# Attention and FFN on eight cores: FFN products as pairs of 64-row tiles, TensorE's order chosen by array mode

### What is the reference?

```
xn = layernorm(x)                      # x: 2 x 8192 x 1024
# attention: seen as 4 x 2048 tokens, 16 heads of 64, one shared K and V of 64
q = (xn @ Wc_down) @ Wq_up             # 1024 -> 512 -> 1024
k, v = (xn @ Wc_down) @ Wkv_up         # 1024 -> 512 -> 64 + 64
s = (causal softmax(q k^T / 8) v) @ Wc_proj
# FFN, hidden 3072, integer weights / 127
h = silu(xn @ Wg^T) * (xn @ Wu^T)
g = silu(h @ Wd^T)
out = x + s * g
```

### What does the change do?

The FFN's gate and up products (and likewise two token tiles of down) are computed together as pairs of 64-row matmuls. In the first phase the low row half accumulates into one bank and the high half into the other; in the second the halves exchange banks, after a wait for the first phase's end. So both kinds of matmul, scores and FFN, use 64-row tiles ("half" mode), and products with V, projections, queries, K, V and transposes use 128 rows ("full" mode). The planner now holds a mode and charges 95 ns when it changes. In half mode it takes a score when a buffer is free, then FFN, and leaves for full mode when the products with V (and other work) in stock come to 1150 ns and ScalarE is planned to be busy for 1200 ns more; in full mode it goes on with V and other work, and returns for a score when ScalarE has less than 350 ns left. Scores are emitted singly, always with two buffers; banks 4, 5 and 7 stay with the other work, and an FFN pair takes two of them. K and V products are planned in smaller pieces. After the last score unit, gate and up go back to the full form.

```diff
-PE_WORK = 1191e3
-SPARE = 40e3
-KEEP = 5
+SHORT = 5
+SWITCH = 95.0
+STORED = 1150.0
+AHEAD = 1200.0
+MARGIN = 350.0
...
+    def pe(step, cost, after=(), sem=None, name=None, mode="full"):
+
+        if mode != p.mode:
+            p.T["tensor"] += SWITCH
+            p.mode = mode
         return p.step("tensor", step, cost, after, sem, 1, name)
...
+    def bank_t():
+
+        if wanted[0] is not None and len(free_banks) < 3 and not brief() and wanted[0]() <= now() + 500.0:
+            return INF
+        return any_bank()
+
+    def brief():
+        return nu < NU and units[nu][0] < SHORT
...
+    def two_t():
+        ts = sorted(ready(*f) for f in free_banks.values())
+        return ts[1] if len(ts) > 1 else INF
+
+    def parted(job):
+
+        return p.at[("phase",) + job].t + 250.0
...
+                bu, fr2 = take(("up", n))
+                for ph in range(2):
+                    if ph:
+                        yield lambda: parted(("gu2", n))
+                    for k2 in range(DK // 2):
+                        end = ph and k2 == DK // 2 - 1
+                        up = pe(("gu2", n, ph, k2), 2 * mm_cost(512),
+                                [gu_tok[n]] + own_f_tok[b] + fr + fr2 if ph + k2 == 0 else [],
+                                f"fill{bu}" if end else "phase" if k2 == DK // 2 - 1 else None,
+                                name=("up", n) if end else ("phase", "gu2", n), mode="half")
...
+        full = [(at_v, "v"), (at_w, "w")]
+        half = [(at_s, "s")] + ([] if lazy_full else [(at_l, "l")])
+        if lazy_full:
+            full.append((at_l, "l"))
+        pick = None
+        if p.mode == "half":
+            stored = stock * 240.0 + (450.0 if at_w <= t0 else 0.0)
+            if at_s <= t0:
+                pick = "s"
+            elif stored >= STORED and (act_left >= AHEAD or nu == NU):
+                pick = "v" if at_v <= t0 else "w"
+            elif blocked and at_v <= t0 and act_left < 600.0:
+                pick = "v"
+            elif short and at_w <= t0:
+                pick = "w"
+            elif not lazy_full and at_l <= t0:
+                pick = "l"
+        else:
+            if at_s <= t0 and act_left < MARGIN:
+                pick = "s"
+            elif at_v <= t0 and (stock > 1 or not at_w <= t0):
+                pick = "v"
+            elif at_w <= t0:
+                pick = "w"
...
+            elif kind == "gu2":
+                n, ph, k2 = step[1:]
+                s, bg, bu = n % WR, p.bank["gate", n], p.bank["up", n]
...
+                if ph == 1 and k2 == 0:
+                    pe.wait_ge(*at("phase", "gu2", n))
+                low, high = (bu, bg) if ph else (bg, bu)
+                for k in (2 * k2, 2 * k2 + 1):
+                    opens, ends = ph == 0 and k == 0, ph == 1 and k == DK - 1
+                    m_low = eng.matmul(bank(low), wgu[0:64, s, ph, k, :], own_f[0:64, :, k, :],
+                                       start=opens, stop=ends)
+                    m_high = eng.matmul(bank(high), wgu[64:128, s, 1 - ph, k, :], own_f[64:128, :, k, :],
+                                        start=opens, stop=ends)
+                if k2 == DK // 2 - 1 and ph == 0:
+                    m_high.then_inc(S["phase"])
...
+            elif kind == "down2":
...
+                t_low, t_high = 2 * tp + ph, 2 * tp + 1 - ph
+                b_low, b_high = p.bank[job[ph]], p.bank[job[1 - ph]]
+                for j in range(2):
+                    m = 12 * half + 2 * i2 + j
+                    opens, ends = ph == 0 and i2 + j == 0, ph == 1 and i2 + j == 6
+                    m_low = eng.matmul(bank(b_low), h_sb[0:64, m, t_low * 128:(t_low + 1) * 128],
+                                       wdr[0:64, n % DR, j, :], start=opens, stop=ends)
+                    m_high = eng.matmul(bank(b_high), h_sb[64:128, m, t_high * 128:(t_high + 1) * 128],
+                                        wdr[64:128, n % DR, j, :], start=opens, stop=ends)
```

More of the change, by code:

```diff
@@ L84, in __init__ @@
         self.units = []
-        self.pe_work = 0.0
+        self.mode = "full"
         self.T = {k: 0.0 for k in self.order}
@@ L94, in expect @@
         self.T[engine] = t + cost
-        if engine == "tensor":
-            self.pe_work += cost
         return t + cost
@@ L133, in ready @@
         return t
-    def pe(step, cost, after=(), sem=None, name=None):
+    def pe(step, cost, after=(), sem=None, name=None, mode="full"):
+        if mode != p.mode:
+            p.T["tensor"] += SWITCH
+            p.mode = mode
         return p.step("tensor", step, cost, after, sem, 1, name)
@@ L167, in make_plan, with any_bank @@
     free_banks = {4: [], 5: [], 7: []}
-    def bank_t():
+    wanted = [None]
+    def any_bank():
         if not free_banks:
@@ L285, in gen_group @@
         b, fr = take(("K", g))
-        mm = pe(("K", g), DK * mm_cost(512), evs + teff_tok + fr, f"fill{b}")
+        for k2 in range(DK // 2):
+            mm = pe(("K", g, k2), 2 * mm_cost(512), evs + teff_tok + fr if k2 == 0 else [],
+                    f"fill{b}" if k2 == DK // 2 - 1 else None, name=("K", g))
+            if k2 < DK // 2 - 1:
+                yield lambda: 0.0
         kev = p.step("vector", ("K", g), 690.0, [mm], f"read{b}", name=("kT", g))
@@ L292, in gen_group @@
         b, fr = take(("V", g))
-        mm = pe(("V", g), 4 * DK * mm_cost(64), fr, f"fill{b}")
+        for jj in range(4):
+            mm = pe(("V", g, jj), DK * mm_cost(64), fr if jj == 0 else [], f"fill{b}" if jj == 3 else None,
+                    name=("V", g))
+            if jj < 3:
+                yield lambda: 0.0
         vev = p.step("vector", ("V", g), 430.0, [mm, t_cst], f"read{b}", name=("v", g))
@@ L407, in make_plan @@
     own_f_free = [None]
+    lazy_mode = ["half"]
     def load_own(b):
@@ L428, in gen_gu @@
             gr = m % 2
[L429 to L434, removed]
-            keep_gu(n)
[L436 to L442, removed]
+            alone = nu == NU
+            lazy_mode[0] = "full" if alone else "half"
+            if not alone:
+                wanted[0] = lambda: max(own_ready(b) if m == 0 else 0.0, ready(gu_tok.get(n)))
+            yield lambda: max(own_ready(b) if m == 0 else 0.0, ready(gu_tok.get(n)), any_bank() if alone else two_t())
+            wanted[0] = None
+            if n == 0:
+                own_f_tok[0] = [own_tok[g] for g in range(4)]
+            keep_gu(n)
             p.before["h1", n] = g_free[gr]
             p.before["tanh", n] = t_free[0]
+            bg, fr = take(("gate", n))
             if alone:
+                for k2 in range(DK // 2):
+                    mm = pe(("gate", n, k2), 2 * mm_cost(512), [gu_tok[n]] + own_f_tok[b] + fr if k2 == 0 else [],
+                            f"fill{bg}" if k2 == DK // 2 - 1 else None, name=("gate", n))
+                    if k2 < DK // 2 - 1:
+                        yield lambda: 0.0
                 th = p.step("scalar", ("tanh_p", n), 480.0, [mm, t_free[0]], "tanh", name=("tanh", n))
@@ L449, in gen_gu @@
                 t_free[0] = h1
-            else:
+                yield lambda: any_bank()
+                bu, fr = take(("up", n))
+                for k2 in range(DK // 2):
+                    mm = pe(("up", n, k2), 2 * mm_cost(512), fr if k2 == 0 else [],
+                            f"fill{bu}" if k2 == DK // 2 - 1 else None, name=("up", n))
+                    if k2 < DK // 2 - 1:
+                        yield lambda: 0.0
+                up = mm
+            else:
+                bu, fr2 = take(("up", n))
+                for ph in range(2):
+                    if ph:
+                        yield lambda: parted(("gu2", n))
+                    for k2 in range(DK // 2):
+                        end = ph and k2 == DK // 2 - 1
[3 more added lines that the diff above has]
+                                name=("up", n) if end else ("phase", "gu2", n), mode="half")
+                        if end:
+                            mm = p.step("tensor", None, 4.0, [], f"fill{bg}", name=("gate", n))
+                        elif k2 < DK // 2 - 1:
+                            yield lambda: 0.0
                 gc = p.step("vector", ("gate", n), 690.0, [mm, g_free[gr]], f"read{bg}", name=("gate_sb", n))
@@ L453, in gen_gu @@
                 th = p.step("scalar", ("tanh", n), 480.0, [gc, t_free[0]], "tanh", name=("tanh", n))
[L454 to L461, removed]
                 h1 = p.step("vector", ("h1", n), 690.0, [th], "h1")
@@ L464, in gen_gu @@
             p.before["h2", n] = list(h_free)
-            h2 = p.step("vector", ("h2", n), 690.0, [h1, mm] + h_free, f"read{bu}", name=("h", n))
+            h2 = p.step("vector", ("h2", n), 690.0, [h1, up] + h_free, f"read{bu}", name=("h", n))
             g_free[gr] = h2
@@ L477, in gen_down @@
     def gen_down(b, nh):
-        mm = None
         n0 = (b * 2 + nh) * 12
         accd = [None] * 4
+        lazy_mode[0] = "half"
         for half in range(2):
```

(235 more changed lines are left out.)

### What did one profiled run look like?

One profiled execution on the slowest core, in us unless ns is written; L12 is line 12 of the kernel. 1 busy time (PEld: TensorE's weight loads), 2 busy tenths in 40 slices (PEclk: granted clock), 3 DMA queues, 4 the chain that ended last, 5 costly groups with the idle time before them and its releaser, 6 DMA issues.

```text
span 1421.2 us, 46289 instructions; the slowest of 8 cores (1410.4 to 1421.2 us)
## 1 busy us (share of the span) xinstructions
PE 1334.7 (94%) x17917; PEld 814.4 (57%) x18048; DVE 656.2 (46%) x1216; ACT 1200.0 (84%) x1254; POOL 213.1 (15%) x433
## 2 busy tenths in 40 slices
PE   2689999999898999999999999999999999999998
PEld 2556555656565655656655656555555555555654
DVE  3677677767574463643523443433222323333234
ACT  3576667677788889799798899799999999999996
POOL 2332222222223210100102110100011200000010
PEclk9999999999999999999999999999999999999999
DMA  9846486698967442321333342122314412211121
GB/s 226 155 111 158 107 186 179 135 219 205 226 184 175 132 157 76 106 76 65 123 122 102 98 126 74 61 76 78 96 50 147 127 32 75 76 61 61 42 73 61
DMA packets 64709, 164.79 MB, mean 116 GB/s; under 512 B 7728, under 2 KB 15152, under 8 KB 64496
## 3 DMA queue, kind: packets, MB, share of 16 engines
q1 hardware_dynamic: 52128, 131.01, 28.8%
q0 software_dynamic: 12368, 30.81, 12.7%
HBM read 151.44 MB, written 33.55 MB: 130 GB/s over the span
## 4 chain that ended last, share of the span: by engine, by line
PE 84%; ACT 5%; issue 4%; DMA 3%; DVE 3%; POOL 0%; DVEq 0%; ACTq 0%; POOLq 0%; SPq 0%
PE ps L1075 23%; PE ps L1045 19%; PE ps L1061 18%; PE ps L1089 11%; ACT p_sb L1273 4%; PE ps L1208 4%; DMA h_sb<-wkv 2%; PE ps L1170 2%; PE ps L1131 2%; PE ps L1120 2%; PE ps L1156 1%; DMA xt<-xb 1%; PE ps L1138 1%; PE ps L1197 1%; ACT p_dg L1273 0%
## 5 line engine op out<-in xcount | busy, mean ns | idle before, releaser
L1273 ACT ACTIVATE p_sb<-ps,nbias 128x1024 bf16<-128x1024 f32 x1024 | 1065.8, 1119 | 124.9 <-PE ps L1045 122.7
L1061 PEld LDWEIGHTS ps<-vaug,p_sb 128*128 128x128 bf16 x8192 | 310.5, 97 | 143.5 <-issue 72.4
L1075 PE MATMUL ps<-own_f,wgu_sb 128*128 128x512 bf16 x1536 | 385.4, 380 | 6.3 <-DVE h_sb L1528 2.8
L1061 PE MATMUL ps<-vaug,p_sb 128*128 128x65 bf16 x8192 | 359.7, 194 | 9.4 <-DVE y_sb L1464 3.6
L1045 PE MATMUL ps<-qT,kT 64*128 64x256 bf16 (+1 forms) x4352 | 333.8, 269 | 3.9 <-ACT p_sb L1273 2.6
L1045 PEld LDWEIGHTS ps<-qT,kT 64*128 64x128 bf16 x4352 | 164.4, 94 | 148.1 <-issue 118.7
L1075 PEld LDWEIGHTS ps<-own_f,wgu_sb 128*128 128x128 bf16 x1536 | 128.2, 97 | 137.0 <-issue 28.5
L1089 PE MATMUL ps<-wdr,h_sb 128*128 128x512 bf16 x690 | 182.6, 380 | 10.9 <-issue 4.3
L1507 DVE COPY g_sb<-ps 128x512 f32<-128x512 f32 x96 | 66.2, 690 | 160.4 <-PE ps L1075 160.3
L1089 PEld LDWEIGHTS ps<-wdr,h_sb 128*128 128x128 bf16 x768 | 60.4, 97 | 64.3 <-issue 20.1
L1280 ACT ACTIVATE t_sb<-g_sb 128x512 f32<-128x512 f32 x96 | 60.8, 633 | 42.1 <-DVE g_sb L1507 41.6
(11 more groups left out here) (111 smaller groups left out, 934.4 us busy)
## 6 DMA issues: line engine op xcount, KB each, us to landing
wgu_sb<-wgub SPq DMA_DIRECT2D x72, 512.0 KB, 3.4
xt<-xb SPq DMA_DIRECT2D x57, 512.0 KB, 9.1
wdr<-wdb SPq DMA_DIRECT2D x72, 256.0 KB, 4.9
wgu_sb<-wgu POOLq DMA_DIRECT2D x24, 512.0 KB, 9.3
wgub<-wgu_sb SPq DMA_DIRECT2D x24, 512.0 KB, 8.5
out<-acc_sb POOLq DMA_DIRECT2D x28, 256.0 KB, 4.1
wdr<-wd POOLq DMA_DIRECT2D x24, 256.0 KB, 10.6
wdb<-wdr SPq DMA_DIRECT2D x24, 256.0 KB, 8.7
```

What stands on the lines that cost most here:

```text
L1061: mm = eng.matmul(ps[:, c:c + 65], pv[:, blk * 128:(blk + 1) * 128], vaug[:, t + tt, 0:65], start=first and i == 0, stop=last and tt == 1, ...
L1075: mm = eng.matmul(bank(b), wgu[:, s, a, k, :], own_f[:, :, k, :], start=k == 0, stop=k == DK - 1)
L1273: act_eng.activation(dst, src, AF.Exp, bias=nbias[:, e % 2, hg // 2:hg // 2 + 1], scale=0.125).then_inc(S["exp"])
```

### What were the times without the change?

| | before |
|---|---|
| median of 3 | 1423.3 us (1422.53 to 1426.76) |
| profiled execution's own time | 1422.75 us |
| its span, slowest core | 1421.2 us (cores 1410.4 to 1421.2) |
| granted TensorE clock, by core | 0.991 to 0.996 |
| PE busy | 1334.7 us (94%) |
| ACT busy | 1200.0 us (84%) |
| DVE busy | 656.2 us (46%) |
| POOL busy | 213.1 us (15%) |
| chain that ended last, by engine | PE 84%, ACT 5%, issue 4%, DMA 3%, DVE 3% |

### Did it help?

The kernel now needs 2.0% more time.

The changed kernel takes 1451.3 us (median; 1447.3 to 1460.6) against 1423.3: the ratio is 1.020, with a 95% interval of 1.015 to 1.025. It is slower by 2%, where a gain of 3.7% was forecast. In some executions the cores of one die run several per cent longer at a lower granted clock; no time here is of these.

What follows compares the result with a forecast made beforehand. TensorE was taken to bound the kernel, with 84% of the chain of waits. 1423 us minus 65 (excursions) plus 8 (bank exchange) plus about 4 (two score buffers) gave 1370 us, range 1332 to 1415.

Steps and rivals of the forecast that it cites:

- Going to full rows for about five V products at once: TensorE's mode changes: scores and FFN share 64-row mode, leaving perhaps 250 to 300 excursions of some 570; 60 to 70 us go.
- The price of one: TensorE's change to full rows and back: 0.22 us for each excursion, about 0.1 of it for the return.
- Two score buffers instead of three: ScalarE, next after TensorE with 192.8 of 200 us busy late: two buffers cost it a few us, about 4.
- FFN pairs were to keep the 512-column pace: FFN matmuls on TensorE: two row halves stream side by side at full rate, so no slowdown was expected.
- The forecast's way to a slower kernel: FFN pairs stream 10% slower over some 500 us, two-bank waits eat the rest: 1435 us; slower given 0.12.
- Exchanging banks: FFN pairs between phases: about 160 drains added, mostly filled by scores, given 8 us.

### Why was the prediction wrong?

**The main cause.** The changed kernel is 2.0% slower because TensorE waits for ScalarE's exps for some 50 us of its slowest core's 1445.8, against 10 us before, while the changes of array mode that it saves are worth only 22 us. The start times in the two traces give minus 22 (changes of mode) and plus 39 us (waits for ScalarE), 17 of the 24.6 us between the two profiled spans; the other 7 or 8 lie in no single place (part of them is a granted clock of 0.92 to 0.96 between 50 and 150 us, by core, against 0.95 to 1.00 before). On the chip, with the exp cut to three quarters of its columns and nothing else changed in either order, the changed kernel went from a ratio of 1.020 to one of 0.997 to the kernel before, with its waits down to 21 us; the kernel before itself, given the same cut, only to 0.992, with its waits down from 10 to 3 us. So the gap between the two shrank from 2.0% to 0.5%, and three quarters of it hung on how long an exp takes. Against the forecast of 1370 us, 81 us are missing: 43 because the changes of mode gave 22 us and not 65, 35 because the waits took 39 us and not 4, and the rest in no single term.

**Going to full rows for about five V products at once was to leave 250 to 300 excursions (changes to full rows and back) of some 570, so that 60 to 70 us go: this step failed, and cost the forecast most.** The price of one was right (0.22 us forecast, 0.21 measured). The count was not: 459, not 250 to 300, so 22 us and not 65. The rule of 1150 ns in stock was read as five score units' products with V, but it also counts 450 ns for any other work that stands ready, and then three units are enough. And in the plan itself the conditions for leaving send TensorE to full rows only some 150 times (this rule 96 times); 311 times it leaves because the FFN has nothing to run: 166 times for want of two free banks, 98 times while it waits for the end of an exchange's first phase, 47 times for other reasons. With two of three banks in a pair, the next pair cannot begin until the last one's gate has been copied out, a wait of 0.95 us at the median in the plan.

**Two score buffers instead of three were to cost ScalarE a few us, 4 in the sum: this step failed, and made a loss of the small gain that was left.** The waits take 39 us, and on TensorE. It was looked at from the wrong side. The question was not whether ScalarE has slack (it had: 84% busy in both kernels) but whether TensorE can go on when an exp is late. TensorE's queue goes in order: at 891 us in the changed kernel's trace a score stands 0.35 us for an exp, and the FFN pair behind it starts only after it. As the plans read, a group of two or three scores with a third buffer meets a buffer that is already free when an exp is 0.2 us late; with single scores on two buffers the next score waits for exactly that exp. 230 scores start 144 ns after the end of the exp that frees their buffer, 32 did before; the mean loss is 159 ns, too short to stand out in a profile where TensorE is 94% busy before and after. With the third buffer taken from the kernel before, and nothing else, such waits rose from 10 to 35 us, but 22 of the 35 lie in one early stretch; from 500 us on they are 11 us, against 4 before and 37 in the changed kernel. So the two buffers alone are the smaller part, and the rest needs the changed order with them.

**FFN pairs were to keep the 512-column pace: right.** A pair takes 216 ns at the median from start to start against 213 of stream, which is what a full matmul of 512 columns takes here too, with twice as many weight loads. The forecast's way to a slower kernel (pairs that stream 10% slower, and waits for two banks) gave nearly the right time, 1435 us, half by luck: the slower pairs aren't there, but the want of two free banks is, as 166 of the departures to full rows. The Trainium skill's "TensorEngine Tiling (Array Packing)", section "Key Properties", says that tiles run in parallel and that a change of tiling mode drains the engine; the trace agrees with both, with 101 ns into 64-row tiles and some 113 out.

**Exchanging banks was to add 8 us of drains: near in size, wrong as a place.** At the exchange itself the second phase starts within 0 to 14 ns of its time. The cost comes with the order: without the exchange the planner leaves half mode 47 times less, which is 7 us, and the kernel took 1436.6 us, 13 us less, with unchanged waits for ScalarE (51 us). It cannot be the main cause, since 1.1% of the 2.0% stay.

**What stays open.** Which part of the change makes the waits is only half told. Two buffers alone raise them under the old order, but to 35 us, not 50, and mostly in one early stretch; no run keeps three buffers under the new order, or scores in groups. The need for two free banks was not taken away by itself either. Two orders meant to take the waits out did not: one that puts scores 150 ns later moved part of them to the products with V (46 us in all, 1457.7 us), and one with the exp's durations set right took 1493.3 us, as its FFN ran out 105 us before its scores. The last quarter of the gap is not placed: with the short exp in both kernels the changed one waits 18.5 us more for ScalarE, and its changes of mode cost some 21 us less, so it should be 2 us faster and is 7 us slower. About as much lies outside of the two sums with the full exp.

### What carries over to other kernels?

When two engines hand work to each other and one has a queue in fixed order, count the buffers between them, and look at the order in which they are used, before counting what the engine saves: here a buffer less and single scores in a new order turned small lateness, 0.16 us on average at 230 places, into lost time on the engine that sets the end, with both engines showing the same busy share as before. Read such losses by start times (a start a fixed 0.14 us after the other engine's end), not by busy or idle time. And a saving that depends on how often a rule fires should be counted from the conditions under which everything else lets it fire; here 264 of 459 departures to full rows came from an FFN that had no bank or was between its phases.

### What did the runs show of the hardware?

- A change from 128-row to 64-row matmuls costs 101 ns on average and one back some 110 (108 to 114, by how a pair's start is counted), in the kernels before and after; in the latter it hardly matters which 64-row work it is (109 to 115 ns out of scores and out of FFN pairs).
- A score that waits for the exp that frees its buffer begins 143 to 146 ns after that exp's end, in every kernel here, and a product with V as long after its exp.
- Two 64-row matmuls of 512 columns, on two row halves and into two banks, start every 216 ns at the median, as one 128-row matmul of 512 columns does, though the weight loads are twice as many.
